# One transpose per edge instead of two: VectorE adds the two gathered rows in a message-passing kernel

## The chip, the cores and the metric

The kernel runs on one core of a Trainium2 chip. The metric is the device time of one execution in microseconds (us), the median over the runs shown.

## What is computed

The reference is a graph layer with an edge network, followed by a graph convolution, over 1024 nodes of 128 features and 32768 edges. The part that matters here is the first layer of the edge network:

```python
h = jnp.maximum(_layernorm(x, axis=-1), 0.0)
nodes_i = node_states[vertices[:, 0]]
nodes_j = node_states[vertices[:, 1]]
messages = _mlp3(jnp.concatenate([nodes_i, nodes_j, edges], axis=1), mW1, mb1, mW2, mb2, mW3, mb3)
summed = segment_sum(messages, vertices[:, 0]) + segment_sum(messages, vertices[:, 1])
```

`_mlp3` has three layers of widths 256, 256 and 128, with a relu after the first and the second. `summed` then enters an update network of the nodes, a second layer norm, and the graph convolution with its degrees and a gelu.

## The kernel before, in words

The first matrix of the edge network is split by rows. Its products with all 1024 nodes are computed once and stored in DRAM as two tables of 1024 rows of 256 numbers: `table_a` for the source end and `table_b` for the destination end. For each edge one row of each is gathered. The two rows must be added, turned (features on partitions) and added to the product of the edge's own 64 features.

The 32768 edges are 256 tiles of 128, in 64 groups of GT = 4 tiles. The stages of neighbouring groups are interleaved by hand. Each engine runs its own queue in order and runs `group(g, b, i)` for each g, where b = g % 2 picks one of two buffers and i = g // 2. Most groups run inside a loop with two of them in its body (`run_groups`), so thresholds of waits there are computed in registers; the first and the last groups are written out.

- **GpSimd** (`gather`, L421) issues eight indirect DMAs a group, L428 and L432 for each of four tiles, into `got`, which is a view of `tab_sb`. Before group g it waits until `z1t_psum` says that TensorE has done the first layer of group g - 2, which frees the buffer.
- **TensorE** (`group`, L630) runs for g: the second layer of g (L566, twelve matmuls); the first layer of g + 1 for half k = 0 of the features (L544 and L546 for the edge features, then the transposes on L554); the scatter of tile 0 of g - 1 (L587); the first layer of g + 1 for k = 1; the third layer of g (L576); in every second group a count window (L597); and the scatter of tiles 1 to 3 of g - 1. A transpose on L554 is a matmul of a gathered 128x128 block with the identity `ident`; both ends accumulate into the same PSUM block, so each of the eight per call is one tile and one end.
- **ScalarE** makes the relus (L758, L764), the copies that round to the fast fp32r format (L751, L777), and `dist` (L770), a 128x1024 table per tile for the incidence.
- **VectorE** (`group`, L940) makes the low parts that fp32r left (L921, L915, L927), the incidence `inc` from `dist` (L937), five pairs of one-hot tiles a group for the counts of edges (L975, L976), and in every second group two reductions (L995, L997).

After the groups, `more_windows` treats the counts that did not fit in the windows, and the update network and the convolution follow.

Of the kernel before, what the change touches and what calls it, by code (L numbers as in the profile page):

```python
# [5 lines left out]
P = 128  # L6
ALU = mybir.AluOpType
# [10 lines left out]
def gnn_preln_kernel(nc, x, src_cols, dst_cols, edge_attr_t, mW1, mb1, mW2, mb2_cols, mW3, mb3,  # L18
# [37 lines left out]
    with ExitStack() as ctx:  # L56
# [3 lines left out]
        def sem(name):  # L60
            return ctx.enter_context(nc.semaphore(name))
# [4 lines left out]
        z1t_bank = bank[4:6]  # L66
# [35 lines left out]
        ident = sb("ident", [P, P])  # L102
# [85 lines left out]
        got = tab_all.rearrange("p (b t s n) -> p b t s n", b=2, t=GT, s=2)  # L188
# [62 lines left out]

        ga_done = [[sem(f"ga_done{b}_{j}") for j in range(GT)] for b in range(2)]
        gb_done = [[sem(f"gb_done{b}_{j}") for j in range(GT)] for b in range(2)]
        e_loaded = [sem("e_loaded0"), sem("e_loaded1")]
        e_cast = sem("e_cast")
        e_ready = sem("e_ready")
# [191 lines left out]
        def _(pe):  # L448
# [3 lines left out]
            for half in range(2):  # L452
                mm = nc.tensor.transpose(bank[4][:, half * P:(half + 1) * P], dst_f[:, half * P:(half + 1) * P], ident[:, :])
# [32 lines left out]
            for c in range(NC):  # L486
                if c % HC == 0:
                    pe.wait_ge(h_ready, c // HC + 1)
                mm = nc.tensor.transpose(bank[c // HC][:, (c % HC) * P:(c % HC + 1) * P], h_sb[:, c, :], ident[:, :])
# [4 lines left out]
            for c in range(NC):  # L494
# [7 lines left out]
                if c == 6:  # L502
                    turn_starts()
                to = tab_bank[c % 4][:, :]
                part = slice(c * P, (c + 1) * P)
# [5 lines left out]
                                 skip_group_check=True).then_inc(tab_psum, 1)  # L511
# [26 lines left out]
            def first_layer(g, b, n, k):  # L538

                if k == 0:  # L540
                    pe.wait_ge(e_ready, g + 1)
                wait(pe, h1_lo_ready, 2 * g + k - 1)
                part = slice(k * P, (k + 1) * P)
                nc.tensor.matmul(z1t_bank[k][:, :], w1e_hi[:, part], e_hl[:, b, :], start=True, stop=False,  # L544
                                 skip_group_check=True)
                nc.tensor.matmul(z1t_bank[k][:, :], w1e_lo[:, part], e_hl[:, b, :], start=False, stop=False,  # L546
                                 skip_group_check=True)
                for t in range(GT):
                    if k == 0:

                        pe.wait_ge(ga_done[b][t], 16 * (n + 1))
                        pe.wait_ge(gb_done[b][t], 16 * (n + 1))
                    for end in range(2):
                        mm = nc.tensor.matmul(z1t_bank[k][:, t * P:(t + 1) * P], got[:, b, t, end, part], ident[:, :],  # L554
                                              start=False, stop=(end == 1), is_transpose=True, skip_group_check=True)
                mm.then_inc(z1t_psum, 1)

            def second_layer(g, b, m):
# [287 lines left out]
        def _(dve):  # L846
# [84 lines left out]
            def incidence(g, t):  # L931

                dve.wait_ge(dist_ready, GT * g + (t + 1))

                wait(dve, scattered, GT * g + (t - 3))
                tile = bass.ds(g * GT + t, 1)
                nc.vector.tensor_scalar(inc[:, t, :], dist[:, t, :], half_gap[:, tile], times[:, tile],  # L937
                                        ALU.is_equal, ALU.mult).then_inc(inc_ready, 1)

            def group(g, b, i):  # L940
                now, nxt, past = exists(g), exists(g + 1), exists(g - 1)
                makes = made_in(i) and not (isinstance(g, int) and g == FIRST)
                if makes:
                    tile0 = window_tile(i + 2)
                    one_hots(i + 2, tile0, b, (0, 1))
                if past:
                    incidence(g - 1, 1)
                if makes:
                    one_hots(i + 2, tile0, b, (2,))
                if past:  # L950
                    incidence(g - 1, 2)
                if nxt:
                    low_first(g + 1, 1 - b, 0)
                if past:
                    incidence(g - 1, 3)
                if makes:
                    one_hots(i + 2, tile0, b, (3,))
                if nxt:
                    low_first(g + 1, 1 - b, 1)
                if exists(g + 2):  # L960
                    low_edges(g + 2, b)
                if makes:
                    one_hots(i + 2, tile0, b, (4,))
                if now:
                    incidence(g, 0)
                    low_messages(g, b)
                if b == 1 and summed_in(i):
                    window_sums(i + 1)

            def window_tile(w):  # L970

# [19 lines left out]
            def window_sums(w):  # L991

                dve.wait_ge(w_out, w + 1)
                counts = ct_sb[:, :, bass.ds(w * WD, WD)]
                nc.vector.tensor_reduce(into_part[:, bass.ds(w * WD, WD)], counts.rearrange("p a d -> p d a"),  # L995
                                        AX_X, ALU.add)
                nc.vector.tensor_reduce(from_part[:, bass.ds(w, 1), :].rearrange("p w a -> p (w a)"), counts,  # L997
                                        AX_X, ALU.add).then_inc(w_sums, 1)
# [221 lines left out]
```

## Time and profile before

| | |
|---|---|
| median of 3 runs | 849.86 us (849.2 to 850.02) |
| the profiled execution: time | 845.19 us |
| its span, first to last instruction | 843.4 us |
| granted TensorE clock, mean | 0.982 |
| TensorE busy | 806.3 us (96%) |
| VectorE busy | 603.9 us (72%) |
| GpSimd busy | 542.8 us (64%) |
| ScalarE busy | 520.6 us (62%) |
| groups run | about 43 us to 801 us |

The span is the time between the first and the last instruction of one profiled execution; the time of that execution is 1.8 us more. "Busy" counts an engine's own work but not its register, semaphore and branch instructions. GpSimd issues DMAs, and the preparation of each is what it is busy with; between two of them it has a gap that counts as idle.

### The profile page before, as it was taken

The numbers are of one execution on the slowest core, as the hardware profiler recorded it, in microseconds if no ns is written. First come the engines' busy times: TensorE is split into PE (matmuls) and PEld (weight loads), VectorE is DVE, ScalarE is ACT, GpSimd is POOL, SyncE is SP. The second block draws the span as 40 slices with busy tenths as digits, with TensorE's granted clock in tenths as the row PEclk, the third lists the DMA queues.
The fourth block names the chain that finished last, engine by engine and source line by source line (L and its number), as shares of the span: only waits on it lengthen the run. The fifth ranks groups of instructions, "written<-read, shape, count | busy, mean of one in ns | idle before, by whom it ended". The sixth has DMA issues, their size and how long they took to land.

```text
span 843.4 us, 16962 instructions
## 1 busy us (share of the span) xinstructions
PE 806.3 (96%) x4774; PEld 689.9 (82%) x4774; DVE 603.9 (72%) x1385; ACT 520.6 (62%) x714; POOL 542.8 (64%) x533
## 2 busy tenths in 40 slices
PE   5868999999999999999999999999999999996988
PEld 3547888888888888888888888888888888885858
DVE  5837777777777777777777777777777777756543
ACT  4215676666667666667766666766666776663631
POOL 4177777777777777777777777777777777771000
PEclk9879999999999999999999999999999999998999
DMA  5334443433333343333333333334333333330000
GB/s 149 119 119 124 123 119 116 118 115 117 117 114 107 115 124 118 114 116 113 106 117 117 117 114 117 107 113 122 119 118 115 115 106 114 117 101 18 1 0 26
DMA packets 42260, 89.37 MB, mean 106 GB/s; under 512 B 11010, under 2 KB 17667, under 8 KB 42243
## 3 DMA queue, kind: packets, MB, share of 16 engines
q0 software_dynamic: 24576, 67.14, 26.1%
q1 hardware_dynamic: 17666, 22.03, 9.3%
q8 instruction: 7, 0.11, 0.1%
q14 instruction: 11, 0.08, 0.0%
HBM read 86.51 MB, written 2.62 MB: 106 GB/s over the span
## 4 chain that ended last, share of the span: by engine, by line
PE 91%; POOL 3%; DMA 2%; DVE 1%; issue 1%; ACT 1%; SPq 0%; DVEq 0%; POOLq 0%
PE bank L587 28%; PE bank L566 20%; PE bank L576 13%; PE bank L554 13%; PE bank L597 4%; PE bank L546 3%; PE bank L544 3%; PE bank L710 2%; POOL tab_sb L428 1%; POOL tab_sb L432 1%; DMA table_b<-tab_sb 1%; PE bank L669 1%; PE bank L506 1%; PE bank L677 0%; DMA tab_sb<-table_b,ends_i 0%
## 5 line engine op out<-in xcount | busy, mean ns | idle before, releaser
L428 POOL DMA_INDIRECT tab_sb<-table_a,ends_i x256 | 268.5, 1049 | 131.8 <-issue 61.5
L432 POOL DMA_INDIRECT tab_sb<-table_b,ends_i x256 | 262.9, 1027 | 78.3 <-issue 78.3
L770 ACT ACTIVATE dist<-iota_h,neg_mid 128x1024 f16<-128x1024 f16 x256 | 293.2, 1146 | 0.0
L937 DVE TENSOR_SCALAR inc<-dist,half_gap,times 128x1024 fp32r<-128x1024 f16 x256 | 207.4, 810 | 113.1 <-ACT dist L770 112.8
L764 ACT ACTIVATE h_sb<-bank,b_sb 128x512 f32<-128x512 f32 x128 | 87.5, 684 | 179.7 <-PE bank L566 179.7
L587 PE MATMUL bank<-inc,m_hi 128*128 128x512 f32 x512 | 170.7, 414 | 0.0
L587 PE MATMUL bank<-inc,m_lo 128*128 128x512 f32 x512 | 159.5, 393 | 0.0
L554 PE MATMUL bank<-ident,tab_sb 128*128 128x128 f32 x1024 | 135.8, 275 | 10.0 <-DMA tab_sb<-table_b,ends_i 10.0
L554 PEld LDWEIGHTS bank<-ident,tab_sb 128*128 128x128 f32 x1024 | 120.6, 142 | 28.8 <-issue 10.5
L976 DVE TENSOR_SCALAR oh_key<-iota_h,key_f,minus_base 128x258 f16 (+1 forms) x330 | 132.5, 401 | 0.0
L758 ACT ACTIVATE h_hi<-bank 128x512 fp32r<-128x512 f32 x128 | 76.6, 599 | 85.2 <-PE bank L554 85.2
L921 DVE SCALAR_TENSOR_TENSOR h_lo<-bank,h_hi 128x512 fp32r<-128x512 f32 x128 | 87.9, 687 | 56.3 <-ACT h_hi L758 56.3
L576 PE MATMUL bank<-w_sb,h_sb 128*128 128x128 f32 x1024 | 124.9, 275 | 0.1
L576 PEld LDWEIGHTS bank<-w_sb,h_sb 128*128 128x128 f32 x1024 | 119.4, 192 | 0.5 <-ACT h_sb L764 0.5
L587 PEld LDWEIGHTS bank<-inc,m_lo 128*128 128x128 f32 x512 | 96.4, 188 | 22.1
L975 DVE TENSOR_SCALAR oh_low<-iota_h,low_f 128x128 f16 (+1 forms) x330 | 87.4, 265 | 24.0 <-issue 21.2
L587 PEld LDWEIGHTS bank<-inc,m_hi 128*128 128x128 f32 x512 | 87.2, 190 | 11.9
L566 PE MATMUL bank<-h_hi,w_hi 128*128 128x512 f32 x256 | 79.8, 393 | 0.2 <-DVE h_lo L921 0.2
L566 PE MATMUL bank<-h_hi,w_lo 128*128 128x512 f32 x256 | 79.3, 391 | 0.0
L566 PE MATMUL bank<-h_lo,w_hi 128*128 128x512 f32 x256 | 79.3, 391 | 0.0
L566 PEld LDWEIGHTS bank<-h_hi,w_lo 128*128 128x128 f32 x256 | 48.3, 189 | 10.2
L566 PEld LDWEIGHTS bank<-h_lo,w_hi 128*128 128x128 f32 x256 | 48.3, 189 | 10.1
(175 smaller groups left out, 700.2 us busy)
## 6 DMA issues: line engine op xcount, KB each, us to landing
e_raw<-edge_attr_t SPq DMA_DIRECT2D x128, 128.0 KB, 3.2
tab_sb<-table_a,ends_i POOLq DMA_INDIRECT x256, 2.8
tab_sb<-table_b,ends_i POOLq DMA_INDIRECT x256, 2.9
table_a<-tab_sb SPq DMA_DIRECT2D x1, 1024.0 KB, 4.6
table_b<-tab_sb SPq DMA_DIRECT2D x1, 1024.0 KB, 7.8
x_sb<-x SPq DMA_DIRECT2D x1, 512.0 KB, 3.9
w_sb<-mW SPq DMA_DIRECT2D x2, 256.0 KB, 3.3
out<-oh_key SPq DMA_DIRECT2D x4, 128.0 KB, 1.8
```

The lines of the kernel that those rows point to most:

```text
L428: nc.gpsimd.indirect_dma_start(got[:, b, t, 0, :], None, table_a, bass.IndirectOffsetOnAxis(ap=ends_i[:, 0, tile:tile + 1], axis=0),).then ...
L432: nc.gpsimd.indirect_dma_start(got[:, b, t, 1, :], None, table_b, bass.IndirectOffsetOnAxis(ap=ends_i[:, 1, tile:tile + 1], axis=0),).then ...
L554: mm = nc.tensor.matmul(z1t_bank[k][:, t * P:(t + 1) * P], got[:, b, t, end, part], ident[:, :], start=False, stop=(end == 1), is_transpos ...
L566: mm = nc.tensor.matmul(z2_bank[m][:, :], w[:, k, m * P:(m + 1) * P], a[:, b, k, :], start=(n == 0), stop=(n == len(parts) - 1))
L576: mm = nc.tensor.matmul(msg_bank[:, t * D:(t + 1) * D], h2_sb[:, k, t * P:(t + 1) * P], w3_sb[:, k, :], start=(t == 0 and k == 0), stop=(k ...
L587: mm = nc.tensor.matmul(acc_bank[n][:, :], part[:, b, t, :], inc[:, t, n * HB:(n + 1) * HB], start=(is_first(g) and t == 0 and part is m_h ...
L764: nc.scalar.activation(h2_sb[:, m, :], z2_bank[m][:, :], ACT.Relu, bias=b2_sb[:, m:m + 1]).then_inc(h2_ready, 1)
L770: nc.scalar.activation(dist[:, t, :], iota_h[:, :], ACT.Abs, bias=neg_mid[:, bass.ds(g * GT + t, 1)]).then_inc(dist_ready, 1)
L921: nc.vector.scalar_tensor_tensor(h1_lo[:, b, k, :], z1t_bank[k][:, :], 0.0, h1_hi[:, b, k, :].bitcast(F32), ALU.max, ALU.subtract).then_in ...
L937: nc.vector.tensor_scalar(inc[:, t, :], dist[:, t, :], half_gap[:, tile], times[:, tile], ALU.is_equal, ALU.mult).then_inc(inc_ready, 1)
L975: nc.vector.tensor_scalar(oh_low[:, slot, j, :], iota_h[:, 0:P], low_f[:, bass.ds(tile, 1)], None, ALU.is_equal)
L976: return nc.vector.tensor_scalar(oh_key[:, slot, j, :, 0:KN], iota_h[:, 0:KR * KN].rearrange("p (r n) -> p r n", r=KR), key_f[:, bass.ds(t ...
```

## The change

VectorE adds the two gathered rows of each edge in place, two tiles in one instruction, so two instructions a group. TensorE then transposes the sum only: four transposes per call of `first_layer` instead of eight. The eight waits on the gathers' semaphores move from TensorE's queue to VectorE's; TensorE waits twice a group on a new semaphore `pair_added` instead. In VectorE's order of work the adds for group g + 1 stand behind the incidence of tile 1 of group g - 1 and the first two one-hot pairs. What GpSimd, ScalarE and SyncE issue is unchanged, and so are the one-hot tiles of the counts.

```diff
@@ first_layer (TensorE)
                 for t in range(GT):
-                    if k == 0:
-                        pe.wait_ge(ga_done[b][t], 16 * (n + 1))
-                        pe.wait_ge(gb_done[b][t], 16 * (n + 1))
-                    for end in range(2):
-                        mm = nc.tensor.matmul(z1t_bank[k][:, t * P:(t + 1) * P], got[:, b, t, end, part], ident[:, :],
-                                              start=False, stop=(end == 1), is_transpose=True, skip_group_check=True)
+                    if k == 0 and t % 2 == 0:
+                        pe.wait_ge(pair_added, 2 * g + (t // 2 + 1))
+                    mm = nc.tensor.matmul(z1t_bank[k][:, t * P:(t + 1) * P], got[:, b, t, 0, part], ident[:, :],
+                                          start=False, stop=True, is_transpose=True, skip_group_check=True)
@@ group (VectorE)
                 if past:
                     incidence(g - 1, 1)
+                if nxt:
+                    add_pairs(g + 1, 1 - b, i + b)
                 if makes:
                     one_hots(i + 2, tile0, b, (2,))
@@ new
+            def add_pairs(g, b, n):
+                for half in range(2):
+                    tiles = slice(2 * half, 2 * half + 2)
+                    for t in (2 * half, 2 * half + 1):
+                        dve.wait_ge(ga_done[b][t], 16 * (n + 1))
+                        dve.wait_ge(gb_done[b][t], 16 * (n + 1))
+                    nc.vector.tensor_tensor(got[:, b, tiles, 0, :], got[:, b, tiles, 0, :], got[:, b, tiles, 1, :],
+                                            ALU.add).then_inc(pair_added, 1)
```

## Rows read from the trace of the kernel before

**Rows 1.** The page: busy time by engine, and the granted clock in 40 slices.
```profile
PE 806.3 (96%) x4774; PEld 689.9 (82%) x4774; DVE 603.9 (72%) x1385; ACT 520.6 (62%) x714; POOL 542.8 (64%) x533
...
PEclk9879999999999999999999999999999999998999
```

**Rows 2.** Windows over two groups: length, busy PE, PEld, DVE, ACT, POOL, clock, DMA.
```profile
401.00:423.80 22.80, 22.80 (x140) 19.86 (x139) 17.31 (x38) 15.49 (x21) 16.62 (x17) 1.00 0.37 115
```

**Rows 3.** Timeline of TensorE (start, length, work, idle before) over two groups.
```profile
400.98 0.61 PE L566 MATMUL bank<-h_hi,w_hi 128*128 128x512 f32 x2
...
404.15 1.03 PE L554 MATMUL bank<-ident,tab_sb 128*128 128x128 f32 x8
404.94 0.71 PE L587 MATMUL bank<-inc,m_hi 128*128 128x512 f32 x2
...
406.40 1.03 PE L554 MATMUL bank<-ident,tab_sb 128*128 128x128 f32 x8
407.28 1.95 PE L576 MATMUL bank<-w_sb,h_sb 128*128 128x128 f32 x16
...
411.83 0.61 PE L566 MATMUL bank<-h_hi,w_hi 128*128 128x512 f32 x2
...
423.79 0.61 PE L566 MATMUL bank<-h_hi,w_hi 128*128 128x512 f32 x2
```

**Rows 4.** Waits between 120 and 740 us: total us, times, longest us.
```profile
DVE inc L937 <- ACT dist L770: 94.0, 109, 1.6
...
POOL tab_sb L428 <- PE bank L554: 48.6, 52, 1.6
DVE h_lo L921 <- ACT h_hi L758: 34.4, 55, 0.6
DVE oh_low L975 <- issue: 18.0, 27, 0.7
```

**Rows 5.** Timeline of GpSimd: starts of groups 2 and 10, then three gathers.
```profile
59.48 0.94 POOL L428 DMA_INDIRECT tab_sb<-table_a,ends_i  x1 [0.30 <-issue]
...
145.43 0.95 POOL L428 DMA_INDIRECT tab_sb<-table_a,ends_i  x1 [0.31 <-issue]
...
409.02 0.95 POOL L432 DMA_INDIRECT tab_sb<-table_b,ends_i  x1 [0.30 <-issue]
410.28 0.95 POOL L428 DMA_INDIRECT tab_sb<-table_a,ends_i  x1 [0.30 <-issue]
...
412.78 1.40 POOL L428 DMA_INDIRECT tab_sb<-table_a,ends_i  x1 [0.30 <-issue]
```

**Rows 6.** Timeline of VectorE in the same stretch.
```profile
402.20 0.81 DVE L937 TENSOR_SCALAR inc<-dist,half_gap,times 128x1024 fp32r<-128x1024 f16 x1
...
404.50 0.81 DVE L937 TENSOR_SCALAR inc<-dist,half_gap,times 128x1024 fp32r<-128x1024 f16 x1 [1.01 <-ACT dist L770]
...
407.09 0.81 DVE L937 TENSOR_SCALAR inc<-dist,half_gap,times 128x1024 fp32r<-128x1024 f16 x1 [0.46 <-ACT dist L770]
...
409.01 0.73 DVE L915 TENSOR_TENSOR e_hl<-e_raw,e_hl 64x512 fp32r<-64x512 f32 x1
409.78 0.26 DVE L975 TENSOR_SCALAR oh_low<-iota_h,low_f 128x128 f16 x1
...
410.27 0.81 DVE L937 TENSOR_SCALAR inc<-dist,half_gap,times 128x1024 fp32r<-128x1024 f16 x1
...
412.55 0.81 DVE L937 TENSOR_SCALAR inc<-dist,half_gap,times 128x1024 fp32r<-128x1024 f16 x1
```

**Rows 7.** One line, L915: the spread of its length in ns.
```profile
L915 DVE TENSOR_TENSOR e_hl<-e_raw,e_hl x64: 689/736/1957, 17.3 to 761.9; 64x512 fp32r<-64x512 f32 x64
```

**Rows 8.** The gathered tile on GpSimd: from issue to landing.
```profile
DMA to landing us min/median/max: 2.6/2.9/4.2
```

**Rows 9.** Timeline of TensorE near the start and near the end of the groups.
```profile
72.14 0.66 PE L554 MATMUL bank<-ident,tab_sb 128*128 128x128 f32 x2 [2.46 <-DMA tab_sb<-table_b,ends_i]
...
757.21 1.04 PE L554 MATMUL bank<-ident,tab_sb 128*128 128x128 f32 x8
```

More of the change, by code:

```diff
@@ L253, in gnn_preln_kernel @@
         gb_done = [[sem(f"gb_done{b}_{j}") for j in range(GT)] for b in range(2)]
+        pair_added = sem("pair_added")
         e_loaded = [sem("e_loaded0"), sem("e_loaded1")]
```

## The prediction

> **What bounds the kernel now.** I read the page first. TensorE is busy 96% of the span, at full granted clock except at both ends [rows 1], so from the groups' start to their end it looks like the bound. The windows over two groups confirm it: 22.80 us of 22.80 busy, clock 1.00, while VectorE works 17.31, ScalarE 15.49 and GpSimd 16.62 [rows 2]. The timeline of TensorE gives the period: an even group starts at 400.98, the odd one at 411.83, the next even one at 423.79. That is 10.85 and 11.96, or 22.81 for two and 11.41 a group on average [rows 3].
>
> The list of waits shows how near the others are. GpSimd has 64% busy on the page, which misleads: a gather takes about 0.95 us of work and 0.30 us of a gap before it, so the queue is taken for 1.25 us at least [rows 5]. In 620 us, some 54 groups, GpSimd waited only 48.6 us for TensorE in 52 waits, each of which includes such a gap [rows 4]. Its own pace is best read where it never waits for TensorE: group 2's first gather starts at 59.48 and group 10's at 145.43, with 0.30 or 0.31 us ahead of each [rows 5]. So 85.95 / 8 = 10.74 us a group. Eight gathers of 1.25 make 10.0; the other 0.74 comes from longer ones such as the 1.40 us at 412.78, which an `inc` on VectorE (412.55 to 413.36) overlaps at its start [rows 5, 6]. GpSimd's slack against TensorE is 11.41 - 10.74 = 0.67 us a group.
>
> **The change, part by part.**
>
> TensorE loses eight transposes a group. From the start of a block of eight to the next matmul it is 404.94 - 404.15 = 0.79 us for k = 0 and 407.28 - 406.40 = 0.88 for k = 1 [rows 3]. (The 1.03 us in the row counts the tail of the last one, which the next work covers.) Half of both is 0.40 + 0.44 = 0.84 us. TensorE alone would need 11.41 - 0.84 = 10.57 us a group. The waits that leave its queue lie under the stream of matmuls, which has no gap there, so I give them nothing.
>
> VectorE gets two adds a group, each of 128x512 fp32 from two SBUF operands. The nearest row is L915, also a two-operand instruction of 512 fp32 a partition in SBUF on half the partitions: 736 ns median, 689 at least [rows 7], and 409.78 - 409.01 = 0.77 us until the next starts [rows 6]. The bounds are 0.69 and 0.81 (the 1024-element `inc` [rows 6]), and I take 0.77, as start to start is what a queue pays. Two adds: 1.54 us. The Trainium skill, "VectorE: DVE Perf Modes", section "The perf-mode tier table", says that an fp32 `tensor_tensor` stays at the slowest rate, and its section "The TRN2 errata" gives (N + 151) / 0.96 ns; by that formula it would be an estimated 691 ns each, or 1.38 us a group, which the 689 ns of the quickest L915 bears out [rows 7]. The four semaphores ahead of each add are read while the instruction before it still works, so I cost them at nothing; if they showed, I would expect no more than the 0.04 us by which 0.77 exceeds 0.73.
>
> VectorE's load becomes 17.31 / 2 = 8.66 us, plus 18.0 / 54 = 0.33 of loop issue [rows 2, 4], plus 1.54: 10.5 us. It now waits (94.0 + 34.4) / 54 = 2.4 us a group for ScalarE [rows 4]. Most of these waits exist because VectorE is early, and work put ahead of them fills them. The adds stand right ahead of the wait of 1.01 us at 404.50 [rows 6]; they push `inc` of tile 2 by a few tenths beyond where `dist` is ready. What cannot be filled is what hangs on TensorE's fresh transposes: relu, then `dist` of tile 3, then `inc`, the wait of 0.46 at 407.09 [rows 6]. Some 0.3 us a group of it stays, so VectorE needs about 10.8. Behind an add that waits for its gather stand `inc` 2 and 3 and both low parts h1_lo, for which TensorE's scatters and its second layer wait. The scatters stand behind the third layer, which works 1.95 us from 407.28, and the second layer starts at 411.83 [rows 3], over 4 us after the transposes, so a slip of some tenths costs TensorE nothing.
>
> Is the first add in time? TensorE starts the transposes 404.15 - 400.98 = 3.17 us into the group; VectorE reaches the add when `inc` from 402.20 is done, at 403.01 or a little before, 2.03 us in; the first add ends at 2.8, in time, and the second at 3.57. Its half is wanted at about 3.17 + 0.2, so it can be 0.2 late in even groups, and a few tenths more when the reductions of the odd group have pushed VectorE. This stall lies inside GpSimd's period, which is longer than TensorE's.
>
> GpSimd does the same eight gathers. Its 10.74 a group is now more than TensorE's 10.57, so it becomes the bound, and TensorE waits for landed rows again as it does near the start. Its own terms can shift: an `inc` costs it nothing when it starts with a gather (410.27 against 410.28, length 0.95) and 0.45 at 412.78 [rows 5, 6]. Four `inc` a group at 0 to 0.46 bound the period by 10.0 and 11.8; I keep the mean seen over eight groups, where the phases differed, and add 0.09 for the moments at which VectorE at 10.8 or TensorE is last instead: 10.83.
>
> **The sum.** GpSimd runs through from 59.48. Group 62 is 61 periods from the end of group 2's slot: 59.48 + 61 x 10.83 = 720.1 ends it; its last gather starts 1.25 before, at 718.9, and lands 2.9 later [rows 8] at 721.8. The second add ends 0.7 later, and the transposes of tiles 2 and 3 another 0.2, at 722.7. Before, those of group 62 were done at 757.21 + 0.79 = 758.0 [rows 9]. The shift is 35.3 us. Three halves of a first layer follow (group 62's second, both of 63), 3 x 0.42 = 1.3 us, in a tail where the gathers are long done. In all 36.6 us: the profiled execution goes from 845.19 to 808.6 us, and the median of the runs, 4.67 us above it, from 849.86 to about 813 us.
>
> **The rivals.**
>
> *TensorE stays the bound.* If GpSimd's collisions cost less than 0.57 us a group, the whole 0.84 us comes back over some 61 groups: 51 us, 799 us. For it: the collisions depend on phase, and some cost nothing. Against it: 0.74 in the mean of eight free-running groups.
>
> *The adds hold the gathers up as `inc` does, or VectorE is the bound.* An `inc` costs GpSimd 0.74 / 4 = 0.185 us on average; two adds of nearly its length would cost 0.17 each, so the period would be 10.74 + 0.34 = 11.08, with my 0.09 11.17, and the time 813 + 0.34 x 61 = 834 us. L915 speaks against it only weakly: its row at 409.01 starts together with the gather at 409.02, which keeps 0.95 us, but in that phase an `inc` is free as well [rows 5, 6]. VectorE at 11.1 to 11.2, from adds of 0.81 and more waits left, gives the same, 830 to 834. The Trainium skill's rule on this is on its page "SBUF — State Buffer", section "SBUF: two separate sides": VectorE locks GpSimd out of the shared port pair in a 2-port mode, or with two SBUF inputs against a GpSimd operation that reads SBUF. By that rule, if preparing a gather (whose indices lie in SBUF) counts as such a read, this rival holds and the time is the 834 us; that `inc` stretches a gather agrees with the first half of it.
>
> *No change, within 0.2%.* VectorE's period would have to be 11.4 again: adds of about 1.05 us each. No row of this kind is so long except one outlier, the 1957 ns of L915 [rows 7].
>
> *Slower.* The lock works the other way: an add waits until GpSimd's preparation of a gather, 0.95 us long three quarters of the time, lets it go. It would take 0.74 us and up to 0.95 more; at 1.5 us the load is 8.66 + 0.33 + 3.0 + 0.3 = 12.3 us a group, 0.9 more than now, which makes 61 x 0.9 = 55 us more: 905 us. It decides from 1.05 us per add on. Against it: L915, started beside a gather, took 0.73 [rows 6]. The other price of stalls would be the clock: after the wait of 2.46 us at 72.14, two transposes took 0.66 us in place of half of the 1.03 that eight take at full clock [rows 3, 9]. Waits of 0.26 us a group are ten times shorter, and I expect the clock to stay at 1.00.
>
> **How the numbers follow.** GpSimd bound at about 10.8: 0.40, with its own range 805 to 822. TensorE bound, 799: 0.15. Adds that hurt the gathers or VectorE bound, 825 to 838: 0.32. No change: 0.03. Slower: 0.10. Likeliest is 813. The range is 799 to 838: it takes in both neighbours and leaves out the last two cases and a little beyond either end. A time within 0.2% of before, 1.7 us, is about what a measurement of this kernel cannot tell from no change. Faster 0.87, same 0.03, slower 0.10.
>
> **What would show it.** In steady groups blocks of four transposes that give way after 0.40 and 0.44 us; adds of 0.69 to 0.77 us; GpSimd with gaps of 0.30 only, and no waits for TensorE; TensorE with short waits before the transposes, put down to VectorE's add or a gather; two groups in 21.5 to 21.8 us; VectorE busy near 20.4 of these. If GpSimd still waits for TensorE, the first rival holds. If its gathers lengthen whenever an add runs, the second does. The prediction is wrong if the adds take over 1 us, if VectorE never waits and TensorE waits for `inc` or h1_lo, or if the clock falls below 1.00 in the groups.

## The result, and the profile after

The changed kernel takes 836.33 us, the median of 9 runs (825.12 to 838.3), against 849.11 us for the kernel before on the same chips (10 runs, 845.72 to 850.02). The ratio is 0.983, with a 95% interval of 0.979 to 0.987. Ratios leave out executions more than 1.5% above the quickest of the same kernel, which here takes away some ordinary ones of the changed kernel and flatters it a little (the medians alone give 0.985). That is 13 us faster, where 36.6 were forecast. The executions of the changed kernel differ more among themselves than those before. The profiled one took 831.63 us, with a span of 829.8.

The page of the changed kernel first: busy time, granted clock, the chain that ended last, and three groups of instructions (busy us, mean ns of one, idle before them).

```profile
PE 764.0 (92%) x4262; PEld 636.2 (77%) x4262; DVE 683.1 (82%) x1513; ACT 520.7 (63%) x714; POOL 563.6 (68%) x533
...
PEclk9968999999999999999999999999999999998999
...
POOL 65%; issue 19%; PE 10%; DMA 2%; DVE 1%; ACT 1%; DVEq 0%; SPq 0%; POOLq 0%; ACTq 0%
...
L429 POOL DMA_INDIRECT tab_sb<-table_a,ends_i x256 | 277.3, 1083 | 103.4 <-issue 77.7
L433 POOL DMA_INDIRECT tab_sb<-table_b,ends_i x256 | 275.5, 1076 | 78.0 <-issue 78.0
...
L978 DVE TENSOR_TENSOR tab_sb<-tab_sb 128x512 f32<-128x512 f32 x128 | 86.4, 687 | 46.4 <-DMA tab_sb<-table_b,ends_i 45.6
```

TensorE's busy time fell by 42.3 us [rows 1], and the chain no longer runs through it: 65% is GpSimd's gathers, and most of the 19% "issue" is the 0.30 us ahead of each. The add takes 687 ns. The list of waits between 120 and 740 us, which answers to [rows 4], says the same:

```profile
POOL tab_sb L429 <- issue: 68.3, 224, 0.3
POOL tab_sb L433 <- issue: 68.0, 223, 0.3
...
DVE tab_sb L978 <- DMA tab_sb<-table_b,ends_i: 33.0, 31, 1.7
DVE inc L936 <- ACT dist L769: 25.9, 57, 0.6
PE bank L553 <- DVE tab_sb L978: 24.9, 27, 1.5
```

GpSimd's wait for TensorE is gone altogether. VectorE waits for gathers to land, and TensorE waits for VectorE's add. The wait of `inc` for `dist` fell from 94.0 to 25.9 us. GpSimd is the bound; what is wrong is its pace:

```profile
44.13 1.10 POOL L429 DMA_INDIRECT tab_sb<-table_a,ends_i  x1 [25.70 <-DMA table_b<-tab_sb]
...
64.38 0.95 POOL L429 DMA_INDIRECT tab_sb<-table_a,ends_i  x1 [0.31 <-issue]
...
218.39 1.17 POOL L429 DMA_INDIRECT tab_sb<-table_a,ends_i  x1 [0.30 <-issue]
...
240.17 1.17 POOL L429 DMA_INDIRECT tab_sb<-table_a,ends_i  x1 [0.30 <-issue]
...
415.78 0.95 POOL L429 DMA_INDIRECT tab_sb<-table_a,ends_i  x1 [0.30 <-issue]
...
438.31 0.95 POOL L429 DMA_INDIRECT tab_sb<-table_a,ends_i  x1 [0.30 <-issue]
...
730.60 1.88 POOL L429 DMA_INDIRECT tab_sb<-table_a,ends_i  x1 [0.30 <-issue]
```

These rows of GpSimd's timeline are the very first gather and the first gathers of groups 2, 16, 18, 34, 36 and 62. From group 2 to 62 it is (730.60 - 64.38) / 60 = 11.10 us a group, not 10.74 [rows 5] or the 10.83 that I took. And there are two arrangements within one execution: two groups take 240.17 - 218.39 = 21.78 us early on and 438.31 - 415.78 = 22.53 later. Over 30 pairs of groups that would be a difference of 22 us; the executions of the changed kernel in this document lie between 818.4 and 838.3 us.

Where the longer arrangement loses it can be read by laying GpSimd's rows beside VectorE's. GpSimd, groups 33 and 34:

```profile
406.53 0.95 POOL L433 DMA_INDIRECT tab_sb<-table_b,ends_i  x1 [0.30 <-issue]
407.78 1.23 POOL L429 DMA_INDIRECT tab_sb<-table_a,ends_i  x1 [0.31 <-issue]
...
417.04 2.51 POOL L433 DMA_INDIRECT tab_sb<-table_b,ends_i  x1 [0.30 <-issue]
```

VectorE, the same stretch:

```profile
404.01 0.80 DVE L936 TENSOR_SCALAR inc<-dist,half_gap,times 128x1024 fp32r<-128x1024 f16 x1
404.73 0.68 DVE L978 TENSOR_TENSOR tab_sb<-tab_sb 128x512 f32<-128x512 f32 x1
407.00 0.69 DVE L978 TENSOR_TENSOR tab_sb<-tab_sb 128x512 f32<-128x512 f32 x1 [1.60 <-DMA tab_sb<-table_b,ends_i]
...
408.09 0.81 DVE L936 TENSOR_SCALAR inc<-dist,half_gap,times 128x1024 fp32r<-128x1024 f16 x1
...
416.73 0.80 DVE L936 TENSOR_SCALAR inc<-dist,half_gap,times 128x1024 fp32r<-128x1024 f16 x1
417.45 1.28 DVE L978 TENSOR_TENSOR tab_sb<-tab_sb 128x512 f32<-128x512 f32 x2
```

The gather at 417.04 took 2.51 us. It began 0.31 us into an `inc`, behind which both adds follow at once, until 418.73; the gather ended 0.82 us after that, at 419.55. A free gather takes 0.95. So it was held near its start for as long as VectorE's run of `inc`, add, add lasted, and then did its remaining 0.8 us. In the other group the second add had to wait 1.60 us for its data, the run was broken, and no gather is that long. In the earlier, shorter arrangement the second add came 0.57 us after the first in the group with the held gather, and that gather takes 1.99 us (the one at 228.95) where it later takes 2.51 to 2.54. The add at 407.00 runs over the later part of the gather at 406.53, which keeps its 0.95 us; the `inc` at 408.09, over the later part of the next one, stretches it to 1.23. So an add holds up only a gather that is at its start, and `inc` holds it up at its start and near its end. Over all traces here this is regular: a gather held at its start ends 0.82 us after what held it, one held near its end by an `inc` ends 0.12 us after that `inc`.

Two smaller things. GpSimd began at 44.13 in place of 39.32, since the table stage ahead of it was 4.8 us slower in this execution. There TensorE's matmuls start 0.43 us after each other:

```profile
23.03 0.63 PE L508 MATMUL bank<-inc 128*128 128x512 f32 x1
23.46 0.63 PE L509 MATMUL bank<-inc 128*128 128x512 f32 x1
```

In the profile of the kernel before they do so only up to 23.8 us and start 0.23 us apart from there on (24.30 and 24.53); here that comes at 39.5 us. The same profile of before has such steps of 0.43 us once more:

```profile
30.68 0.63 PE L526 MATMUL bank<-inc,u_node_lo 128*128 128x512 f32 x1
31.11 0.63 PE L526 MATMUL bank<-inc,u_node_hi 128*128 128x512 f32 x1
```

There the granted clock is 0.50 (31.0 to 33.5 us), the lower of its two levels (1.2 GHz), and where the steps are 0.23 us it is 1.00. So the slow table stage very likely ran at the lower level too. The 1.00 that the profile prints for it says nothing against that, since the clock records of the two traces begin only at 23.8 and 39.5 us, just where the steps shorten. Why the clock rose so much later in one execution stays open (TensorE was busy without a gap from 20 us on in both), but it belongs to the execution and not to the change: when the changed kernel ran again (experiment 8), the steps were 0.23 us by 24.6 us and the first gather came at 40.98. The runs of the kernel before fall into two clusters some 4 us apart, at about 845 and 849, and its profiled execution was one of the quick ones.

TensorE's blocks of four transposes have the length that was expected: 0.35 and 0.43 us to the next matmul (418.65 to 419.00, and 420.47 to 420.90 below).

```profile
418.65 0.60 PE L553 MATMUL bank<-ident,tab_sb 128*128 128x128 f32 x4
419.00 0.70 PE L586 MATMUL bank<-inc,m_hi 128*128 128x512 f32 x2
...
420.47 0.60 PE L553 MATMUL bank<-ident,tab_sb 128*128 128x128 f32 x4
420.90 1.95 PE L575 MATMUL bank<-w_sb,h_sb 128*128 128x128 f32 x16
```

### The profile page after: what moved, and what is told of

It reads as the page before. It is cut to its first block, busy times and chain, and to the rows that moved or that the text cites. A ratio compares the mean times of both kernels' runs of the same rounds, so it can differ in the third digit from the quotient of the medians.

```text
span 829.8 us, 16153 instructions
## 1 busy us (share of the span) xinstructions
PE 764.0 (92%) x4262; PEld 636.2 (77%) x4262; DVE 683.1 (82%) x1513; ACT 520.7 (63%) x714; POOL 563.6 (68%) x533
## 4 chain that ended last, share of the span: by engine, by line
POOL 65%; issue 19%; PE 10%; DMA 2%; DVE 1%; ACT 1%; DVEq 0%; SPq 0%; POOLq 0%; ACTq 0%
POOL tab_sb L429 33%; POOL tab_sb L433 33%; PE bank L709 2%; PE bank L586 1%; DMA table_b<-tab_sb 1%; PE bank L668 1%; PE bank L507 1%; DMA b_row<-mb 1%; PE bank L510 0%; PE bank L575 0%; PE bank L676 0%; PE bank L662 0%; PE bank L509 0%; PE bank L508 0%; DMA tab_sb<-table_b,ends_i 0%
## 5 line engine op out<-in xcount | busy, mean ns | idle before, releaser
L429 POOL DMA_INDIRECT tab_sb<-table_a,ends_i x256 | 277.3, 1083 | 103.4 <-issue 77.7
L433 POOL DMA_INDIRECT tab_sb<-table_b,ends_i x256 | 275.5, 1076 | 78.0 <-issue 78.0
L936 DVE TENSOR_SCALAR inc<-dist,half_gap,times 128x1024 fp32r<-128x1024 f16 x256 | 213.3, 833 | 31.5 <-ACT dist L769 30.9
L575 PE MATMUL bank<-w_sb,h_sb 128*128 128x128 f32 x1024 | 126.6, 277 | 0.1
L978 DVE TENSOR_TENSOR tab_sb<-tab_sb 128x512 f32<-128x512 f32 x128 | 86.4, 687 | 46.4 <-DMA tab_sb<-table_b,ends_i 45.6
L553 PE MATMUL bank<-ident,tab_sb 128*128 128x128 f32 x512 | 88.0, 282 | 37.2 <-DVE tab_sb L978 37.2
L553 PEld LDWEIGHTS bank<-ident,tab_sb 128*128 128x128 f32 x512 | 63.4, 142 | 66.2 <-DVE tab_sb L978 49.3
L986 DVE TENSOR_SCALAR oh_low<-iota_h,low_f 128x128 f16 (+1 forms) x330 | 89.8, 272 | 11.1 <-issue 8.1
```

The costliest lines, as they stand in the source:

```text
L429: nc.gpsimd.indirect_dma_start(got[:, b, t, 0, :], None, table_a, bass.IndirectOffsetOnAxis(ap=ends_i[:, 0, tile:tile + 1], axis=0),).then ...
L433: nc.gpsimd.indirect_dma_start(got[:, b, t, 1, :], None, table_b, bass.IndirectOffsetOnAxis(ap=ends_i[:, 1, tile:tile + 1], axis=0),).then ...
L575: mm = nc.tensor.matmul(msg_bank[:, t * D:(t + 1) * D], h2_sb[:, k, t * P:(t + 1) * P], w3_sb[:, k, :], start=(t == 0 and k == 0), stop=(k ...
L986: nc.vector.tensor_scalar(oh_low[:, slot, j, :], iota_h[:, 0:P], low_f[:, bass.ds(tile, 1)], None, ALU.is_equal)
```

## The experiments

All medians are device times; ratios are against the kernel before on the same chip (848.6 to 848.8 us there). Experiments 1, 2, 3 and 5 ran on one chip, 4, 6, 7 and 8 on a second, 9 and the repetition of 6 on a third. "Pace" is the mean time of a group's eight gathers between 100 and 700 us of the profile.

**1. One transpose, no adds.** TensorE waits for the gathers itself and transposes the source row only.

```diff
@@ first_layer (TensorE)
-                    if k == 0 and t % 2 == 0:
-                        pe.wait_ge(pair_added, 2 * g + (t // 2 + 1))
+                    if k == 0:
+                        pe.wait_ge(ga_done[b][t], 16 * (n + 1))
+                        pe.wait_ge(gb_done[b][t], 16 * (n + 1))
@@ group (VectorE)
-                if nxt:
-                    add_pairs(g + 1, 1 - b, i + b)
```

> Leaves out the rows of table_b: TensorE transposes one row per edge, nobody adds the second; the gathers stay. Theory A (the adds hold GpSimd's gathers up): without adds GpSimd falls back to its own pace of 10.74 us a group or a little less, gathers of 2 us and more vanish, and the time is 12 to 25 us below the changed kernel's 836, about 812 to 822. Rival B (the gathers are long because at a GpSimd-bound pace the phases of inc against them are unlucky, adds or no adds): the pace stays at 11.1 to 11.3 us a group, time about 832 to 838.

Measured: 810.7 us, ratio 0.957 (0.953 to 0.961), pace 10.82. The page's groups of gathers:

```profile
L429 POOL DMA_INDIRECT tab_sb<-table_a,ends_i x256 | 272.4, 1064 | 103.2 <-issue 77.7 <-DMA table_b<-tab_sb 25.5
L433 POOL DMA_INDIRECT tab_sb<-table_b,ends_i x256 | 261.9, 1023 | 78.0 <-issue 78.0
```

GpSimd is still the bound ("issue" is all it waits for), but the gathers are shorter and none is over 1.6 us. The time is 1.3 us below the range that was set. So some 25 us of the forecast gain go with the adds on VectorE (836.33 against 810.7, on different chips), and what GpSimd alone leaves possible in this order is near the forecast of 813.

**2. The adds, and both transposes.** The adds as in the changed kernel, with TensorE's work as before (the destination row counts twice).

```diff
-                    mm = nc.tensor.matmul(z1t_bank[k][:, t * P:(t + 1) * P], got[:, b, t, 0, part], ident[:, :],
-                                          start=False, stop=True, is_transpose=True, skip_group_check=True)
+                    for end in range(2):
+                        mm = nc.tensor.matmul(z1t_bank[k][:, t * P:(t + 1) * P], got[:, b, t, end, part], ident[:, :],
+                                              start=False, stop=(end == 1), is_transpose=True, skip_group_check=True)
```

> The adds in place as in the changed kernel, but TensorE transposes both rows again (the second row thus counts twice). Theory A: gathers lengthen as in the changed kernel, GpSimd's pace is 11.1 to 11.3 against TensorE's 11.41, so both are close and the time is 849 to 856, no gain; mean gather length about 1.08 us, up from 1.04. Rival B: gathers as in the kernel before (mean 1.03 to 1.05), time 849 to 851. Rival C (VectorE's load is what binds): VectorE 10.5 of 11.4 us, time 860 or more.

Measured: 850.97 us, ratio 1.005 (1.002 to 1.007), pace 11.41. GpSimd's timeline has the long gather here too,

```profile
412.41 2.59 POOL L433 DMA_INDIRECT tab_sb<-table_b,ends_i  x1 [0.30 <-issue]
```

with VectorE's run beside it:

```profile
412.17 0.80 DVE L937 TENSOR_SCALAR inc<-dist,half_gap,times 128x1024 fp32r<-128x1024 f16 x1
412.89 1.29 DVE L979 TENSOR_TENSOR tab_sb<-tab_sb 128x512 f32<-128x512 f32 x2
```

The mean gather grows to 1.12 us (1.08 expected). The adds alone use up all of GpSimd's slack, and cost nothing more only because TensorE's period was as long.

**3. An instruction of one operand in place of the add.**

```diff
-                    nc.vector.tensor_tensor(got[:, b, tiles, 0, :], got[:, b, tiles, 0, :], got[:, b, tiles, 1, :],
-                                            ALU.add).then_inc(pair_added, 1)
+                    one = got[:, b, 2 * half, :, :].rearrange("p s n -> p (s n)")[:, 0:511]
+                    nc.vector.tensor_scalar(one, one, 1.0, None, ALU.mult).then_inc(pair_added, 1)
```

> In place of each add an instruction of one SBUF operand over 511 fp32 numbers, an odd count, times one (leaves out the second rows). It keeps the semaphores and the place in the queue. Theory A, port part (two SBUF operands are what holds the gather): if this instruction takes about 0.69 us it runs at the plain rate and holds nothing: pace 10.7 to 10.8, time 812 to 822. If it takes 0.42 us or less it runs in the faster two-port way like inc and says less. Rival B (time in the queue or phase is what counts): pace as in the changed kernel, 832 to 838.

Measured: 833.64 us, ratio 0.983 (0.978 to 0.988), pace 11.21, and the instruction takes 436 ns:

```profile
L979 DVE TENSOR_SCALAR tab_sb<-tab_sb 128x511 f32<-128x511 f32 x128 | 54.0, 436 | 70.8 <-DMA tab_sb<-table_b,ends_i 70.6
```

The odd count did not slow it, so it was no test of the number of operands. But an instruction of 0.44 us with less load on VectorE holds the gathers up as much as the add: VectorE's load is not the matter.

**4. A reduction in place of the add.** It stands at the same place and reads and writes the same 512 numbers, from one operand (the second rows are left out).

```diff
-                    nc.vector.tensor_tensor(got[:, b, tiles, 0, :], got[:, b, tiles, 0, :], got[:, b, tiles, 1, :],
-                                            ALU.add).then_inc(pair_added, 1)
+                    nc.vector.tensor_reduce(got[:, b, tiles, 0, :], got[:, b, tiles, 0, :].unsqueeze(3),
+                                            AX_X, ALU.add).then_inc(pair_added, 1)
```

> In place of each add a reduction over an axis of one, of the same 512 fp32 numbers, one SBUF operand (leaves out the second rows). The page's other reductions on VectorE start inside gathers that keep their 0.95 us. Theory A (what counts is whether the instruction holds the path that the gathers need, alone or in a chain behind inc): if it takes 0.6 to 0.75 us, VectorE carries the same load as with the adds, but the pace is 10.7 to 10.85 us a group and the time 809 to 816, as without adds (810.7). Rival C (VectorE's load and its waits set the pace): 828 to 838 as in the changed kernel.

Measured: 800.81 us, ratio 0.944 (0.940 to 0.948), pace 10.63. VectorE:

```profile
426.29 0.80 DVE L936 TENSOR_SCALAR inc<-dist,half_gap,times 128x1024 fp32r<-128x1024 f16 x1
427.01 1.27 DVE L978 TENSOR_REDUCE tab_sb<-tab_sb 128x512 f32<-128x512 f32 x2
```

GpSimd beside it:

```profile
426.60 1.31 POOL L433 DMA_INDIRECT tab_sb<-table_b,ends_i  x1 [0.30 <-issue]
```

This is the sharpest control. The instruction takes 678 ns in the mean (the add 687) and stands in the same place. The gather shown begins 0.31 us into the `inc`, just as the one at 417.04 of the changed kernel did, and the two instructions behind the `inc` take 1.27 us against 1.28. Yet it takes 1.31 us in place of 2.51: it ends 0.82 us after the `inc` and takes no notice of the reductions. All of its kind do: with two reductions close behind the `inc` there are 26 such gathers between 100 and 700 us, of 1.31 to 1.34 us; with two adds there are 14 and 26 in the two profiles of the changed kernel, of 2.50 to 2.58. A gather that starts in the midst of a reduction keeps its 0.95 us. The same load on VectorE, without the hold, gives 800.8 us in place of 836 (831 on this chip). It was even faster than I expected, and than the kernel without adds: what VectorE does between two `inc` also shifts these against the gathers, here to the good (their mean is 1.023 us, against 1.047 without adds).

**5. Everything apart.** inc 1, one-hot pair, add, pair, add, pair.

```diff
-                    one_hots(i + 2, tile0, b, (0, 1))
                 if past:
                     incidence(g - 1, 1)
+                if makes:
+                    one_hots(i + 2, tile0, b, (0,))
                 if nxt:
-                    add_pairs(g + 1, 1 - b, i + b)
+                    add_pairs(g + 1, 1 - b, i + b, (0,))
+                if makes:
+                    one_hots(i + 2, tile0, b, (1,))
+                if nxt:
+                    add_pairs(g + 1, 1 - b, i + b, (1,))
@@ add_pairs
-            def add_pairs(g, b, n):
+            def add_pairs(g, b, n, halves):
-                for half in range(2):
+                for half in halves:
```

> The changed kernel with VectorE's order inc 1, one-hot pair, add, one-hot pair, add, one-hot pair, inc 2, so that no add touches an inc or the other add. Theory A with chains (a waiting gather is let in at the first gap, and inc, add, add back to back make one hold of up to 2.2 us): no gather above 1.6 us, extra work of the gathers falls from 1.8 to 2.5 us per two groups to 1.6 to 1.9, time 820 to 830. Rival B: the same as the changed kernel, 832 to 838. If single adds held as much as chains do per us, also 832 to 838.

Measured: 816.99 us, ratio 0.964 (0.960 to 0.968), pace 10.87, no gather over 1.51 us. Better than expected by 3 us.

**6. The adds together, inc 1 first.**

```diff
                 if makes:
                     tile0 = window_tile(i + 2)
-                    one_hots(i + 2, tile0, b, (0, 1))
                 if past:
                     incidence(g - 1, 1)
+                if makes:
+                    one_hots(i + 2, tile0, b, (0, 1))
                 if nxt:
                     add_pairs(g + 1, 1 - b, i + b)
```

> The changed kernel with only inc 1 moved: inc 1, two one-hot pairs, add, add, one-hot pair, inc 2. The adds touch each other but no inc. Theory A with chains: the longest hold is two adds, 1.3 us, so gathers reach about 2.0 us at most, and the time lies between the version with everything apart (817.0) and the changed kernel (836): 818 to 828. Rival D (what helped the version apart was inc 1 going earlier, not the distance of the adds): 815 to 819, no gathers above 1.6 us. Rival B (placement is noise): about 836.

Measured: 802.66 us, ratio 0.945 (0.940 to 0.950), pace 10.62, no gather over 1.31 us; a miss on the good side. The range of the rival, that the earlier place of inc 1 is what helps, was missed too (815 to 819), though its sign came, no gather above 1.6 us. Again, with more executions:

> The version with inc 1 first, two one-hot pairs, both adds, a one-hot pair, once more and in more rounds: 799 to 805 us if 802.7 was no accident of one chip; up to 817 if it falls into a worse arrangement in some executions.

Measured: 803.53 us (799.32 to 804.12), ratio 0.947 (0.944 to 0.950). It computes the whole reference, and is the fastest version that does: 45 us below the kernel before and some 28 to 33 below the change (831.19 and 836.33). VectorE, from the first of the two profiles:

```profile
416.86 1.49 DVE L979 TENSOR_TENSOR tab_sb<-tab_sb 128x512 f32<-128x512 f32 x2
```

GpSimd:

```profile
417.11 1.25 POOL L433 DMA_INDIRECT tab_sb<-table_b,ends_i  x1 [0.30 <-issue]
```

The two adds take 0.67 and 0.69 us, so 0.12 us lies between them, and that is enough: the gather is let in after the first one and ends 0.82 us behind it, after 1.25 us in place of 2.51. In 29 of 57 groups the adds touch each other. TensorE is busy 99.7% or more of each 100 us between 200 and 700 us: its own 10.57 us and GpSimd's pace nearly coincide.

**7. A longer run.** One-hot pairs 0, 1 and 2, then inc 1, add, add, inc 2.

```diff
-                    one_hots(i + 2, tile0, b, (0, 1))
+                    one_hots(i + 2, tile0, b, (0, 1, 2))
                 if past:
                     incidence(g - 1, 1)
                 if nxt:
                     add_pairs(g + 1, 1 - b, i + b)
-                if makes:
-                    one_hots(i + 2, tile0, b, (2,))
```

> The changed kernel with only a one-hot pair moved ahead: one-hot pairs 0, 1, 2, then inc 1, add, add, inc 2 back to back. Theory A with chains: a hold of up to 2.9 us, gathers of up to 3 us or more where the gather data has landed, pace 11.2 to 11.6 us a group, 838 to 855. Rival B (chain length is of no matter): 830 to 838.

Measured: 842.56 us, ratio 0.993 (0.990 to 0.995), pace 11.29, 52 gathers over 1.6 us between 100 and 700 us (26 in the changed kernel). The time lies in the range set, but the reason given for it does not hold. VectorE:

```profile
402.29 0.81 DVE L936 TENSOR_SCALAR inc<-dist,half_gap,times 128x1024 fp32r<-128x1024 f16 x1
403.01 1.29 DVE L976 TENSOR_TENSOR tab_sb<-tab_sb 128x512 f32<-128x512 f32 x2
404.22 0.81 DVE L936 TENSOR_SCALAR inc<-dist,half_gap,times 128x1024 fp32r<-128x1024 f16 x1
```

GpSimd:

```profile
402.77 2.37 POOL L433 DMA_INDIRECT tab_sb<-table_b,ends_i  x1 [0.30 <-issue]
```

The gather ends at 405.14, 0.84 us after the second add and only 0.12 us after the last `inc`. So this `inc` adds nothing to the hold, and no gather here is over 2.43 us, where up to 3 us or more was expected. The kernel is slow by more held gathers, not by longer ones.

**8. The changed kernel again.**

> The changed kernel again, to stand beside the others on this chip: 830 to 838 us, GpSimd never waiting for TensorE, gathers of 1.08 us on average, some of 2.0 and of 2.5 us.

Measured: 831.19 us (818.42 to 836.29), ratio 0.970 (0.962 to 0.977). The ratio rests on two of the four executions; by the medians it is 0.979. The profiled execution, at 836.29 us, ran in the longer arrangement from the start (pace 11.26, gathers up to 2.58 us).

**9. Run or place?** Experiments 5 and 6 share something else: inc 1 goes first. Three orders were to tell the two apart. In the first only the third one-hot pair moves ahead of the adds, so that inc 2 touches them; in the second inc 1 goes first and the adds follow at once; in the third each of the three stands between one-hot pairs.

```diff
 # a: pairs 0 and 1, inc 1, pair 2, add, add, inc 2
 # b: inc 1, add, add, pairs 0, 1 and 2, inc 2
 # c: pair 0, inc 1, pair 1, add, add, pair 2, inc 2
```

a: 

> The changed kernel with inc 1 where it was, and only the third one-hot pair moved from behind the adds to between inc 1 and the adds; inc 2 now follows the second add at once. Theory A2 (the dear chain is any run of inc and adds that starts with inc 1, because the data of the second half has landed before it): gathers of 2.3 us become rare or vanish ahead of the adds, but add, add, inc 2 is a run of 2.2 us too, so 815 to 835. Rival D (inc 1 going earlier is what helped): 828 to 838, as the changed kernel. If 800 to 808, only the neighbourhood of inc 1 and the adds matters.

b: 

> inc 1 first, as in the 802.7 us version, but the adds right behind it and all three one-hot pairs after them. Theory A2 (neighbourhood): gathers over 1.6 us return, 815 to 835. Rival D (the place of inc 1): 799 to 806, none over 1.6 us. Here the adds also stand two one-hot pairs earlier, so VectorE may wait 1 us more for the landing; that alone would not lengthen gathers.

c: 

> One-hot pair, inc 1, one-hot pair, both adds, one-hot pair, inc 2: inc 1 is one pair later than in the 802.7 us version and stays apart from the adds. Theory A2: 800 to 812, no gather over about 1.9 us. Rival D: between 803 and 836, around 818.

Measured: a 838.58 us, ratio 0.990 (0.987 to 0.994); b 804.73 us, ratio 0.949 (0.944 to 0.953); c 809.93 us, ratio 0.956 (0.953 to 0.960). Taken as they were set, the rival "inc 1 going earlier is what helps" did better: b and c lie in its ranges and a misses by 0.6 us, while the theory of the runs missed a and b and had c alone. Between 100 and 700 us GpSimd waits for nothing in any of these kernels, so the time can differ only by the lengths of its gathers, and the place of inc 1 can act only through these. The traces show how. VectorE in b:

```profile
417.25 0.81 DVE L936 TENSOR_SCALAR inc<-dist,half_gap,times 128x1024 fp32r<-128x1024 f16 x1
417.98 0.67 DVE L977 TENSOR_TENSOR tab_sb<-tab_sb 128x512 f32<-128x512 f32 x1
419.86 0.69 DVE L977 TENSOR_TENSOR tab_sb<-tab_sb 128x512 f32<-128x512 f32 x1 [1.21 <-DMA tab_sb<-table_b,ends_i]
```

The adds come so early that the second half has not landed. VectorE waits for it in nearly every group (57 waits, 50.2 us, between 120 and 740 us, against 31 and 33.0 us in the changed kernel), and in that pause the gather is let in. The run of inc, add, add that the code asks for does not happen. In a the two adds and inc 2 do follow each other. VectorE:

```profile
404.81 1.29 DVE L979 TENSOR_TENSOR tab_sb<-tab_sb 128x512 f32<-128x512 f32 x2
406.01 0.81 DVE L936 TENSOR_SCALAR inc<-dist,half_gap,times 128x1024 fp32r<-128x1024 f16 x1
```

and GpSimd:

```profile
404.84 2.10 POOL L433 DMA_INDIRECT tab_sb<-table_b,ends_i  x1 [0.30 <-issue]
```

This gather is held by the adds, and as in experiment 7 not by the `inc` behind them: it ends at 406.94, 0.84 us after the second add.

To see it over whole traces I took every unbroken run of `inc` and adds on VectorE's timeline from 100 to 700 us, and put each gather's surplus over 0.948 us down to the run that overlaps it most. A pause of up to 0.15 us is not counted as a break:

| kernel | run as it happened | count | length, us | surplus per run, us |
|---|---|---|---|---|
| before | inc | 210 | 0.81 | 0.19 |
| changed | inc | 162 | 0.84 | 0.09 |
| changed | inc, add | 29 | 1.40 | 0.64 |
| changed | inc, add, add | 25 | 2.07 | 1.00 |
| changed, again | inc, add, add | 26 | 2.00 | 1.55 |
| adds, both transposes (2) | inc, add, add | 49 | 2.02 | 1.22 |
| longer run (7) | inc, add, add, inc | 28 | 2.74 | 1.36 |
| order a | add, add, inc | 37 | 2.02 | 0.96 |
| one operand (3) | inc, and two of them | 21 | 1.49 | 0.96 |
| all apart (5) | add | 110 | 0.69 | 0.21 |
| adds together (6, again) | inc | 226 | 0.83 | 0.07 |
| adds together (6, again) | add, add | 37 | 1.32 | 0.31 |
| order b | inc, add | 55 | 1.41 | 0.24 |
| longer run (7) | inc, add | 24 | 1.40 | 0.85 |
| reduction (4) | inc, and two reductions | 41 | 2.05 | 0.35 |

Runs of an `inc` and two adds cost 1 us and more; the same length made of reductions behind an `inc` costs 0.35. A pause within a run matters although the table leaves it out: the 18 such runs of the changed kernel with no pause over 0.05 us cost 1.28 us each. Shorter runs mostly cost 0.2 to 0.4, but they show that phase matters as well: "inc, add" costs 0.64 in the changed kernel, 0.24 in order b and 0.85 in the longer-run kernel (24 of them). A run must meet the start of some gather when it is longer than the 1.25 us from one gather to the next; a shorter one can fall between. The lone `inc` shows the phase too: it costs 0.19 us before, 0.20 without adds, 0.11 with everything apart and 0.07 with the adds together. That is why the adds together (803 us) beat everything apart (817 us), although their runs are longer. So it is shown that `inc` and the adds hold gathers up, and that a run holds one gather as a whole up to its last add. How much of the step from 836 to 803 us is the length of the runs and how much their phase against the gathers was not separated.

## Why the prediction came out as it did

**What bounds, and the turn to GpSimd: right.** TensorE gave back 42.3 us of busy time; the blocks shrank to 0.35 and 0.43 us (0.40 and 0.44 forecast); GpSimd stopped waiting for TensorE in all groups; VectorE waited for landings and TensorE for adds. The clock stood at 1.00 from 74 to 756 us. The measured 836.33 us lies in the stated range, near its upper end, but the gain is about a third of the one forecast.

**The add's cost: its length right, its step too large.** It takes 687 ns, the lower bound of 0.69 to 0.81; start to start, for which I took 0.77, it is nearer 0.60 (two take 1.28). The Trainium skill's formula ("VectorE: DVE Perf Modes", "The TRN2 errata") gives 691. VectorE was no bound: with the reduction, it worked 92% to 93% of the time at 800.8 us.

**The failed step: "Its 10.74 a group ... I keep the mean seen over eight groups ... and add 0.09".** GpSimd's pace was taken to be a property of the kernel before that the change leaves alone, with a bound from `inc` only. It measured 11.10: 0.27 x 61 = 16.5 us more than my 10.83. The cause was among the rivals, "the adds hold the gathers up as `inc` does", at 11.17 and 834 us, but I gave it 0.32 against 0.40. What spoke against it, an L915 that costs a gather nothing, I had called weak for a good reason: an `inc` in the same phase was free too [rows 5, 6]. I then weighed it as if it were evidence. The trace of the kernel before had the row that tells, at another place. VectorE:

```profile
191.74 0.69 DVE L915 TENSOR_TENSOR e_hl<-e_raw,e_hl 64x512 fp32r<-64x512 f32 x1
```

GpSimd:

```profile
191.86 1.40 POOL L432 DMA_INDIRECT tab_sb<-table_b,ends_i  x1 [0.41 <-issue]
```

This gather starts 0.12 us into an L915 and ends 0.83 us after it: a two-operand instruction holds a gather at its start, on half the partitions already. And I priced each add as a lone instruction, 0.17 us; alone it does cost 0.21 (experiment 5). That adds placed right behind an `inc` make one hold of 2 us, costing 1.0 to 1.55, I did not see, though the diff shows them adjacent.

**The rest of the sum.** The first gather came at 44.13 in place of 39.32: 4.8 us, of the execution and not of the change. With the 16.5 it makes 808.6 + 21.3 = 829.9, and the profile has 831.63. Of the remaining 1.7 some 0.8 lie in group 62, whose eight gathers took 11.58 us, and 1.0 at the very end: from the start of the last 80 matmuls to the end of the span it is 13.9 us here and 12.9 before. Why is open; no add is near it. The median is higher by another 4.7 us, as most executions spend more of their groups in the longer arrangement; that this is what distinguishes them is likely by its size but was seen in two profiles only.

One reading of the working was off without touching the sum. The two transposes of 0.66 us at 72.14 were set against half of the 1.03 us of eight [rows 3, 9]; two take 0.44 us at full clock (744.70 to 745.14 in the changed kernel). The granted clock was 0.50 there, so the conclusion, a lower clock after that wait, stands.

**The two-operand rule behind that rival.** The trace bears out the Trainium skill, "SBUF — State Buffer", "SBUF: two separate sides", in both halves: `inc` holds the gathers up, and so does an add of two SBUF operands, while a reduction of one operand of the same length does not. The rule says that two SBUF operands matter only against a GpSimd operation that reads SBUF. That fits what was seen, a hold at the gather's start and none at its end, if its indices are read at the start; which part of a gather's preparation reads them was not measured.

**The other rivals.** "TensorE stays the bound, 799" did not hold for the change, but experiments 4 and 6 came to 800.8 and 802.7 once the gathers were let through. "VectorE is the bound" is excluded by the same two. "Slower" did not come: no add of the changed kernel took over 0.70 us. The adds are not held, they hold (the mean `inc` did grow, from 810 to 833 ns).

## What to carry to other kernels

When one engine's work is cut, look at how long the next one's period is in the state that the change creates, not in the old one: GpSimd's pace depended on what VectorE ran beside it. In these kernels VectorE instructions with two SBUF operands, and fast ones like `inc`, delay the preparation of indirect DMAs, and adds right behind an `inc` delay it as one long instruction. So put something that does not hold between them. Here one-hot tiles and the low parts that read PSUM do not: a gather that starts during one of them, with no `inc` or add beside it, never takes over 0.98 us. Moving one `inc` ahead of two one-hot pairs was worth some 30 us. Try more than one order, though: parting everything was worth 14 us less than leaving the adds together.

## What the runs showed of the hardware that was not expected

- A reduction of 128x512 fp32 in SBUF (678 ns) leaves gathers at 0.95 us where an add of the same size makes them wait.
- A one-operand `tensor_scalar` over 511 fp32 numbers takes 436 ns, and holds gathers up as well (runs of `inc` and two of them, 1.49 us long, cost 0.96).
- A gather held at its start finishes 0.82 us after the last add of the run; only `inc`, not an add, also delays its end (to 0.12 us after the `inc`), by 0.28 us in the row at 407.78. An `inc` right behind an add does not prolong the hold.
- Two engines that hold each other up, GpSimd's gathers by `inc` and adds and the adds by landings, can settle into an arrangement, and one execution can change to another midway: in the changed kernel 21.78 us per two groups around 220 us, 22.53 around 420 us.
- In the table stage the matmuls start 0.43 us apart up to 23.8 us in one execution and up to 39.5 us in another, and 0.23 us apart from there on; the first gather comes up to 4.8 us later for it.
